# The fourth stage's MLP of a graph network in units of four blocks, with the first scatters worked in between

### What is the reference?

```python
def layernorm(x): return (x - mean(x)) / sqrt(var(x) + 1e-5)

# third: messages over edges, then a dense part for each node
h = relu(concat([edge_attr, x[src], x[dst]]) @ W1 + b1)
h = relu(h @ W2 + b2)
dh = segment_sum(h @ W3 + b3, dst) / count[:, None]
hv = layernorm(x + dh) * g1 + beta1
dh = relu(hv @ Wd1 + bd1) @ Wd2 + bd2
x = layernorm(x + layernorm(hv + dh) * g2 + beta2)

# fourth: rows of the target, weighted and summed by the source
h1 = segment_sum(weight[:, None] * x[dst], src) / (degree[:, None] + 1e-6)
x = layernorm(x + concat([x, h1]) @ W_last)
```

### Which lines change?

The seven looped groups become 13 units of four blocks, written out in 19 steps. In step n unit n has its first norm, unit n-2 its second and unit n-3 its third; their roots are taken together, by a square root on ScalarE and a few steps on VectorE in place of GpSimd's powers. The units are double buffered. From the seventh step on, twelve of the scatter's 208 batches run between the units, batch by batch, on one PSUM bank for the spread (7), one for the picked rows (2) and one for the merge (3); the rest go as before, with two banks each. `table_x` is stored unit by unit, and each half of windows is loaded when the units that it needs have landed. W3's bias is added to X in one pass ahead of the third layer's edges and taken from beta2; gain and shift of the first norm go into Wd1, bd1, bd2 and a diagonal matrix, in the setup. The removed functions stand above; the added core:

```diff
...
+        def blocks_in(u):
+            return len(unit_blocks(u)) if 0 <= u < UNITS else 0
+        def norm_sets(n):
+            sets = [(k, u, blocks_in(u)) for k, u in ((0, n), (1, n - 2), (2, n - 3))]
+            return [(k, u, c) for k, u, c in sets if c]
+        def norm_columns(n):
+            sets = norm_sets(n)
+            return sets[0][0] * UNIT, sets[-1][0] * UNIT + sets[-1][2]
...
+            for m in range(LAST_HALVES):
+                for u in range(0 if m == 0 else 2 * m + 1, 2 * m + 3):
+                    sp.wait_ge(t_ready[3], u + 1)
+                    sp.dma_start(unit_rows(table_x, u), unit_of(X, u)).then_inc(t_stored[3], 16)
+                sp.wait_ge(t_stored[3], 16 * (2 * m + 3))
+                load_last(m // 2, m % 2)
+            with sp.Fori(LAST_HALVES // 2, ITERATIONS) as i:
                 for b in range(2):
                     load_last(i, b)
...
+            def normalised(to, source, n, k, u):
+                z = n % 2
+                for j in range(blocks_in(u)):
+                    c = k * UNIT + j
+                    last = nc.scalar.activation(to[:, j, :], source[:, j, :], ACT.Identity,
+                                                bias=m_shift[z][:, c:c + 1], scale=m_rstd[z][:, c:c + 1])
+                return last
+            def hidden(u):
+                act.wait_ge(ffn_product, u)
                 for h in range(4):
+                    act.wait_ge(hid_product, 4 * u + h + 1)
+                    w = P * blocks_in(u)
+                    nc.scalar.activation(HD[h][:, 0:w], bank(4 + h % 2)[:, 0:w], ACT.Relu,
+                                         bias=ebd1[:, h:h + 1]).then_inc(hid_ready, 1)
+            def mixed_batch(t):
+                return t // 4, t % 2, (t // 2) % 2, t, t % 2
+            def mlp_step(n):
+                z = n % 2
+                if norm_sets(n):
+                    lo, hi = norm_columns(n)
+                    act.wait_ge(var_made, 1 + 2 * LAST_HALVES + n + 1)
+                    nc.scalar.activation(m_sd[z][:, lo:hi], m_var[z][:, lo:hi], ACT.Sqrt).then_inc(sd_made, 1)
+                    act.wait_ge(root_ready[3], n + 1)
+                if blocks_in(n):
+                    normalised(A_in[n % 2], A_in[n % 2], n, 0, n).then_inc(v_ready, 1)
+                if 0 <= n - LAG - 1 < MIXED:
+                    weigh(*mixed_batch(n - LAG - 1), 2)
+                if blocks_in(n - 2):
+                    normalised(Y[n % 2], Y[n % 2], n, 1, n - 2).then_inc(z_ready, 1)
+                if blocks_in(n):
+                    act.wait_ge(turned[3], n + 1)
+                    if n >= 2:
+                        act.wait_ge(ffn_product, n - 1)
+                    w = P * blocks_in(n)
+                    nc.scalar.copy(XT_in[n % 2][:, 0:w], bank(1)[:, 0:w]).then_inc(acc_set[3], 1)
+                if blocks_in(n - 3):
+                    normalised(unit_of(X, n - 3), Y[(n - 3) % 2], n, 2, n - 3).then_inc(t_ready[3], 1)
+                if blocks_in(n):
+                    hidden(n)
+                if 0 <= n - LAG - 1 < MIXED:
+                    if n == LAG + 1:
+                        act.wait_ge(row_index, 1)
+                    evacuate_r(*mixed_batch(n - LAG - 1), 3)
...
                 step(nc.vector.tensor_tensor(vec[:, VB3, :], vec[:, VB3, :], bank(5)[:, 0:P], ALU.add))
+                nc.vector.tensor_tensor(vec[:, VBD2, :], vec[:, VBD2, :], vec[:, VBE1, :], ALU.add)
+                nc.vector.tensor_tensor(vec[:, VBE2, :], vec[:, VBE2, :], vec[:, VB3, :], ALU.subtract)
+                nc.vector.tensor_tensor(diag_g1[:], ident[:], vec[:, VG1, :], ALU.mult)
+                nc.vector.tensor_copy(stage[:, P:3 * P], bank(5)[:, P:3 * P]).then_inc(setup_dloc, 1)
+                dve.wait_ge(setup_tr, 3)
+                nc.vector.tensor_tensor(ebd1[:], ebd1[:], blocks_of(bank(4), P, 4)[:, :, 0], ALU.add)
+                step(nc.vector.tensor_scalar(EWd1[:], EWd1[:], stage[:, P:P + 1], None, ALU.mult))
...
+            step(nc.vector.tensor_tensor(X[:], X[:], over(vec[:, VB3, :], BLOCKS), ALU.add))
             dve.wait_ge(q_product, UNITS)
             step(nc.vector.memset(acc[:], 0.0))
...
+            def spread_alone(t):
+                par = t % 2
+                dve.wait_ge(l_dst, t + 1)
+                if t >= 2:
+                    dve.wait_ge(m_product, t - 1)
+                nc.vector.tensor_scalar(OT[par][:].rearrange("p a b -> p (a b)"), bank(7), iop[:, 0:1], None,
+                                        ALU.is_equal).then_inc(l_ot, 1)
+            def equal_alone(t):
+                par = t % 2
+                dve.wait_ge(l_bc, t + 1)
+                if t >= 2:
+                    dve.wait_ge(r_product, t - 1)
+                nc.vector.tensor_tensor(ET[par][:], blocks_of(bank(7), P, BATCH),
+                                        along(srcF[:, t * BATCH:(t + 1) * BATCH]), ALU.is_equal).then_inc(l_eq, 1)
+            def unit_statistics(n, k, source, u):
+                for j in range(blocks_in(u)):
+                    last = nc.vector.bn_stats(m_stats[n % 2][:, k * UNIT + j, :], source[:, j, :])
+                return last
+            def mean_and_residual(u):
+                dve.wait_ge(product[3], u + 1)
+                if u >= 2:
+                    dve.wait_ge(turned[3], u - 1)
+                for j, node in enumerate(unit_blocks(u)):
+                    last = nc.vector.scalar_tensor_tensor(A_in[u % 2][:, j, :], bank(0)[:, j * P:(j + 1) * P],
+                                                          cinv[:, node:node + 1], X[:, node, :], ALU.mult, ALU.add)
+                last.then_inc(product_read[3], 1)
+                dve.wait_ge(product_read[3], u + 1)
+            def ffn_and_bias(u):
+                n = blocks_in(u)
+                dve.wait_ge(ffn_product, u + 1)
+                if u >= 2:
+                    dve.wait_ge(t_ready[3], u - 1)
+                nc.vector.tensor_tensor(Y[u % 2][:, 0:n, :], blocks_of(bank(6), P, n), over(vec[:, VBD2, :], n), ALU.add
+                                        ).then_inc(ffn_read, 1)
+                dve.wait_ge(ffn_read, u + 1)
+            def scale_and_residual(u):
+                y = Y[u % 2][:, 0:blocks_in(u), :]
+                dve.wait_ge(z_ready, u + 1)
+                step(nc.vector.tensor_tensor(y, y, over(vec[:, VG2, :], blocks_in(u)), ALU.mult))
+                step(nc.vector.tensor_tensor(y, y, unit_of(X, u), ALU.add))
+                step(nc.vector.tensor_tensor(y, y, over(vec[:, VBE2, :], blocks_in(u)), ALU.add))
+            def mlp_step(n):
+                z = n % 2
+                if blocks_in(n):
+                    mean_and_residual(n)
+                    last = unit_statistics(n, 0, A_in[n % 2], n)
+                if 0 <= n - LAG - 1 < MIXED:
+                    spread_alone(n - LAG - 1)
+                if blocks_in(n - 2):
+                    ffn_and_bias(n - 2)
+                    last = unit_statistics(n, 1, Y[n % 2], n - 2)
+                if blocks_in(n - 3):
+                    scale_and_residual(n - 3)
+                    last = unit_statistics(n, 2, Y[(n - 3) % 2], n - 3)
+                if norm_sets(n):
+                    step(last)
+                    for k, u, c in norm_sets(n):
+                        for j in range(c):
+                            last = nc.vector.bn_aggr(m_mv[z][:, k * UNIT + j, :], m_stats[z][:, k * UNIT + j, :])
+                    step(last)
+                    lo, hi = norm_columns(n)
+                    v, y, a = m_var[z][:, lo:hi], m_y[:, lo:hi], m_a[:, lo:hi]
+                    nc.vector.tensor_scalar(v, m_mv[z][:, lo:hi, 1], EPS, None, ALU.add).then_inc(var_made, 1)
+                if 0 <= n - LAG - 1 < MIXED:
+                    equal_alone(n - LAG - 1)
+                if norm_sets(n):
+                    dve.wait_ge(sd_made, 1 + 2 * LAST_HALVES + n + 1)
+                    inverse_root(y, a, v, m_sd[z][:, lo:hi])
+                    step(nc.vector.scalar_tensor_tensor(m_rstd[z][:, lo:hi], a, 1.5, y, ALU.add, ALU.mult))
+                    nc.vector.scalar_tensor_tensor(m_shift[z][:, lo:hi], m_mv[z][:, lo:hi, 0], -1.0, m_rstd[z][:, lo:hi],
+                                                   ALU.mult, ALU.mult).then_inc(root_ready[3], 1)
+            dve.wait_ge(e_added, STEPS)
+            for n in range(MIXED + LAG + 1):
+                mlp_step(n)
...
+            def mean_product(u):
+                pe.wait_ge(product_read[3], u)
+                for j, node in enumerate(unit_blocks(u)):
+                    last = mm(bank(0)[:, j * P:(j + 1) * P], acc[:, node * P:(node + 1) * P], EW3[:],
+                              start=True, stop=True)
+                last.then_inc(product[3], 1)
+            def turn_input(u):
+                pe.wait_ge(v_ready, u + 1)
+                pe.wait_ge(acc_set[3], u)
+                for j in range(blocks_in(u)):
```

(187 more changed lines are left out.)

33 lines of the change are left out of this document (3 added, 30 removed).

### Where does the old version spend its time?

How to read it: one execution, slowest core, us unless ns; L and a number is a source line. 1 busy time by engine, 2 the same in 40 slices (tenths; PEclk the granted TensorE clock), 3 DMA queues, 4 the chain that set the end, 5 groups by cost and what they waited for, 6 DMA issues and landing times.

```text
span 6228.3 us, 87926 instructions
## 1 busy us (share of the span) xinstructions
PE 3963.4 (64%) x21107; PEld 3320.2 (53%) x21109; DVE 2970.4 (48%) x6786; ACT 1028.9 (17%) x3122; POOL 4490.6 (72%) x4210
## 2 busy tenths in 40 slices
PE   3343434565656555555568888888866666666664
PEld 3333334565656533333358888888544444444443
DVE  6555556555555555556555555555631111111114
ACT  2222223000000100000021111111322222222222
POOL 7777775777777677777756777776148888888884
PEclk6656556656565655655579999999865555555556
DMA  4111112111111211111134555554035555545554
GB/s 158 53 52 53 53 52 61 52 52 52 52 52 52 65 52 53 53 53 53 53 89 146 152 152 151 151 152 136 12 52 73 70 73 70 73 69 73 69 73 103
DMA packets 553804, 484.84 MB, mean 78 GB/s; under 512 B 101081, under 2 KB 480345, under 8 KB 553762
## 3 DMA queue, kind: packets, MB, share of 16 engines
q0 software_dynamic: 226304, 272.90, 21.7%
q1 hardware_dynamic: 321074, 208.24, 11.3%
q10 hardware_dynamic: 6384, 3.21, 0.2%
HBM read 399.56 MB, written 84.39 MB: 78 GB/s over the span
## 4 chain that ended last, share of the span: by engine, by line
DMA 31%; POOL 23%; PE 22%; issue 16%; DVE 4%; ACT 2%; ACTq 1%; DVEq 1%; another core or an unknown queue 0%; POOLq 0%; SPq 0%
POOL space L535 18%; DMA sums<-R,RX 17%; DMA space<-table,IX 8%; PE ps L1408 8%; POOL sums L589 4%; DMA space<-in_x,IX 4%; PE ps L1558 3%; PE ps L1559 3%; PE ps L1568 2%; PE ps L1577 2%; DMA space<-table_p,IX 2%; PE ps L1557 2%; ACT space L637 2%; DVE acc L1004 1%; PE ps L1545 1%
## 5 line engine op out<-in xcount | busy, mean ns | idle before, releaser
L535 POOL DMA_INDIRECT space<-table,IX x1664 | 1583.9, 952 | 576.1 <-issue 512.9
L1408 PE MATMUL ps<-space 128*128 128x128 f32 x4992 | 1140.7, 421 | 1099.3 <-ACT space L637 563.9
L1408 PEld LDWEIGHTS ps<-space 128*128 128x128 f32 x4992 | 1066.7, 325 | 1167.9 <-issue 877.7
L589 POOL DMA_INDIRECT sums<-R,RX x832 | 1287.7, 1548 | 277.7 <-issue 228.6
L1004 DVE TENSOR_TENSOR acc<-acc,ps 128x128 f32 x2496 | 717.0, 287 | 900.4 <-PE ps L1408 639.6
L535 POOL DMA_INDIRECT space<-table_p,IX x832 | 784.9, 943 | 353.6 <-issue 285.0
L535 POOL DMA_INDIRECT space<-in_x,IX x832 | 789.1, 948 | 258.5 <-issue 252.7
L1657 PE MATMUL ps<-Mw,ET 128*128 128x128 f32 x1664 | 428.3, 438 | 492.9 <-ACT Mw L839 492.9
L1310 DVE TENSOR_TENSOR ET<-ps,srcF 128x512 f32<-128x512 f32 x208 | 143.9, 692 | 1180.4 <-PE ps L1657 1166.0
L1657 PEld LDWEIGHTS ps<-Mw,ET 128*128 128x128 f32 x1664 | 367.9, 326 | 552.9 <-ACT Mw L839 413.5
L615 ACT COPY IX<-srcI 128x8 int32 (+1 forms) x418 | 81.3, 195 | 2717.9 <-DMA space<-table,IX 1977.9
(11 more groups left out here) (201 smaller groups left out, 5665.3 us busy)
## 6 DMA issues: line engine op xcount, KB each, us to landing
space<-in_edge_attr_t SPq DMA_DIRECT2D x104, 512.0 KB
space<-table_q SPq DMA_DIRECT2D x832, 64.0 KB
space<-table_x SPq DMA_DIRECT2D x832, 64.0 KB
space<-table,IX POOLq DMA_INDIRECT x1664, 2.5
space<-in_x,IX POOLq DMA_INDIRECT x832
space<-table_p,IX POOLq DMA_INDIRECT x832
sums<-R,RX POOLq DMA_INDIRECT x832, 3.3
sums<-zeros SPq DMA_DIRECT2D x30, 320.0 KB, 4.7
```

The costliest lines, as they stand in the source:

```text
L535: pool.indirect_dma_start(G[b][:, j, :], None, table, bass.IndirectOffsetOnAxis(ap=IX[b][:, j:j + 1].bitcast(u32), axis=0),).then_inc(gath ...
L589: pool.indirect_dma_start(sums_d[table], bass.IndirectOffsetOnAxis(ap=RX[q % 2][:, j:j + 1].bitcast(u32), axis=0), R[q % 2][:, j, :], None ...
L1408: last = mm(bank(2 * b, 2)[:, j * P:(j + 1) * P], rows[:, j, :], O[b][:, j, :], start=True, stop=True)
```

### How fast was the old version?

| | before |
|---|---|
| median of three runs | 6224.09 us (6220.82 to 6238.45) |
| the profiled execution's own time | 6230.57 us |
| its span | 6228.3 us |
| first copy of the MLP starts | 4365.09 us |
| last store of `table_x` on the chain of waits starts | 4580.36 us, 2.97 us |
| first copy into R on the chain starts | 4597.39 us, 0.49 us |
| first transfer of a scatter on the chain starts | 4601.09 us |
| TensorE busy, share of the span | 3963.4 us, 64% |
| GpSimd busy, share of the span | 4490.6 us, 72% |

### What did the forecast say?

GpSimd's fixed-rate scatters were taken to set the pace once fed by a TensorE-bound MLP: 55 us gained by the sixth batch, some 5 us given back, 50 us left. Forecast 6174 us, 8 in 10 between 6128 and 6210.

### What happened to the run time?

The kernel now needs 1.3% less time.

The changed kernel took 6148.74 us (median of four runs, 6147.48 to 6148.95); the kernel before, in four runs, 6225.22 us (6220.82 to 6238.45). The ratio is 0.9873, with a 95% interval of 0.9856 to 0.989: 76.5 us less. The two profiled executions differ by a little more, 6228.3 us of span before and 6146.4 after, 81.9 us, because the profiled one of before (6230.57 us) lies above its median.

A forecast was written before the change was run, and what follows sets the result against it.

The forecast's parts named there:

- The path: MLP stretch before the first scatter: scatter rate stays, only its start and feed change; 55 us gained by the sixth batch.
- the step's length: MLP steps: 13 us of TensorE per unit of four blocks, with waits 14 to 15 us a step without a batch.
- its gain is mostly covered: MLP: one root chain replaces the GpSimd powers but feeds the same TensorE, so it gains little; no size given.
- a batch's price in a step: Steps 7 to 12: two products, about 2 us apiece, and two small broadcasts make 19 to 20 us a step.
- the sixth batch: Last batch beside the units: ready near 4,583 us, where before it would be ready in effect at 4,638 us.
- the refill: Pipeline behind batch 12: with the last units' stores and the added pass over X, gives back some 5 us.
- The diagonal product: MLP on TensorE: the residual's identity pass becomes a full product, at about even cost.
- The 0.334 us ahead of each scatter: GpSimd's scatter stage: 1.548 us a scatter plus this gap, 1.88 us; a batch of four takes 7.53 us.
- The added pass over X: Counted with the last units' stores and the pipeline's refill as giving back some 5 us together.
- The way to slower: MLP steps: TensorE idles, clock falls to 0.50, steps take 20 and 29 us, time 6,250 us; slower had chance 0.04.

### Why was the prediction right, and its gain too small?

The forecast was 6174 us, 50 us less than before; measured were 6148.74 us, inside its range of 6128 to 6210. The path was right. Several steps were sized too long, all in the same direction, and the range was wide enough for it.

**The main cause.** The measured gain of 76.5 us comes in two nearly equal parts. With the MLP in units and one root chain, but with no batch between the units, the kernel took 6189.39 us, 38.8 us less than the kernel before beside it (6228.23); the batches between the units brought the other 40.7 us, to 6148.74 (together 79.5, since the kernel before beside it took 3.0 us longer than in the first comparison). In the traces: GpSimd's scatters run at about 1.86 us each in both kernels, set the pace of the stage behind the MLP, and began 124 us earlier (4599.12 to 4475.12 us); 38.3 us of that were given back in gaps while the first eight batches shared their steps with units, and 3.4 us over the rest.

**Right: the path.** The prediction said that only the scatters' start and their feed count, and that the early batches come slower than GpSimd could take them. The seven gaps before the first batches' scatters show that, and so does the run with the batches two steps later, whose eighth batch and last scatter came 9 us later in its profiled execution.

**Wrong: the step's length, and what sets it.** The prediction read TensorE's 185 busy microseconds out of 235 as the bound, put a step without a batch at 14 to 15 us, and said that one root chain feeds the same TensorE, "so its gain is mostly covered". Steps without a batch took 12.37 us, and the chain of waits over one of them has no TensorE row: the step is a ring of ScalarE and VectorE. With the root chain split in three again the kernel took 6199.78 us, 51.0 us more than with one. In the profiled executions about 7 us of that arose ahead of the MLP; the rest is the added chains, the added roots' place in ScalarE's queue, and a clock of 0.50 that followed TensorE's longer waits. A step at a clock of 1.00, with no TensorE row in its chain of waits, grew by 1.92 us (to 14.29), so the one chain was not covered; how much of the gain it carries isn't shown. A high busy share was taken for a bound, without the chain of waits over the same stretch, which in the kernel before already held GpSimd's powers and VectorE's norms and passes and no TensorE row (4417 to 4486 us), though some 11 us in each 24 of it have no cause in the profile.

The Trainium skill bears on this in VectorE: DVE Perf Modes, section "The TRN2 errata — SBUF-src ops pay a fixed extra latency per instruction": "a single large tile pays it once; many small tiles pay it per-tile." The traces agree: the root's multiply steps took 0.163 us on 4 columns, in the run with three chains, and 0.171 us on the merged 12.

**Mis-sized: a batch's price in a step.** The prediction put a step with a batch at 19 to 20 us; the six of them took 15.0 us on average (from the square root at 4458.88 to that at 4548.65 us). That is the largest miss of the sum: 28 of the 35 us by which the sixth batch came earlier than forecast lie in these six steps (90 us in place of 118). It took the batch's products at about 2 us for eight passes, the price at the lower clock; they took 0.89 us. In these steps TensorE is in the chain, as this piece of the changed kernel's chain of waits shows, from one unit's hidden products (L1652) over the merge (L1723), the products back, the picked rows (L1713), the next unit's mean (L1633), VectorE's residual (L1283) and spread (L1259) and the batch's second broadcast (L1677) to the next hidden products, 14.3 us later:

```profile
4482.99 3.88 PE ps L1652 x8
4486.87 0.89 PE ps L1723 x8
...
4492.38 0.89 PE ps L1713 x8
4493.27 0.91 PE ps L1633 x8
...
4494.21 1.14 DVE space L1283 x4
...
4496.24 0.66 DVE OT L1259
...
4496.95 0.39 PE ps L1677
...
4497.33 3.02 PE ps L1652 x6
```

So the sixth batch was on GpSimd at 4548.03 us, not 4,583, and 88 us ahead of the kernel before, not 55. The steps behind the units, the refill and the slightly slower pace took back 6 us of this until the last scatter, where 5 had been allowed.

**Smaller terms.** The diagonal product was taken as about even with the identity pass; it took 20.4 us in all against 15.2. The 0.334 us ahead of each scatter hold the 21.85 us ahead of the first one; without it they are 0.308, and the scatters came every 1.856 us, not 1.88.

**The added pass over X** cost next to nothing: it takes 6.69 us on VectorE, but the last addition of the third layer's edges ended only 2.6 us later in the profiled execution (4367.54 against 4364.90 us). The pass lies in a wait of VectorE's: from the row index made ahead of it to the clearing of the sums behind it pass 18.2 us, where the kernel before, without the pass, has 19.3.

**The way to slower,** by which dependent steps drop TensorE's clock to 0.50 and cost 20 and 29 us, didn't come: the clock was 1.00 over the steps without a batch, with TensorE busy for 49.6 of 60 us. In the six steps with a batch it was 0.92; it fell to 0.50 for some 3 us in four of them, and in three of these the eight hidden products took 5.3 to 5.4 us in place of 3.9. Added up like the forecast, seven steps of 20 and six of 29 us would have given about 6,270 us, not the 6,250 named.

What was not settled: how the first part, the MLP in units, splits up. In the profiled executions 10.0 us of it are the last store and window load, which no longer lie between the last norm and the first picked rows, and the MLP itself is 37.7 us shorter. At a clock of 1.00 in both, seven blocks took 24.3 us before (GpSimd's roots at 4440.18 and 4464.43 us) and four blocks 12.37 without a batch; over 49 blocks that would be 18 us, an estimate. The other 20 would lie in the two stretches at 0.50, the opening and the end. No run held the clock alone, or GpSimd's powers alone.

### What carries over to other kernels?

When one engine's fixed-rate stage follows a dense one, feed it from inside the dense stage even if it starves: here each batch lengthened a step by 2.6 us on average and took 7.4 us of scatters off the end. Several small statistics in one chain cost hardly more than one of them (0.171 us a step on 12 columns, 0.163 on 4), and a ring of two engines sets a pipelined step even beside an engine that is busy for 80% of it; read the chain of waits over one period before trusting a busy share. Price products at the clock of the stretch that they will stand in, not of the one they come from.

### What was unexpected of the hardware?

TensorE's clock has two levels, 2.4 GHz (1.00) and 1.2 GHz (0.50). Inside the dense MLP of the kernel before it fell twice for about 20 us; in the new one it stayed up over the steps without a batch and fell for some 3 us at a time behind them. Stretches of before, then of after; the first busy time is TensorE's, and the granted clock is the third number from the end:

```profile
4395.00:4405.00 10.00, 10.00 (x44) 8.15 (x43) 0.00 (x0) 0.00 (x0) 0.00 (x0) 0.57 0.01 2
...
4515.00:4525.00 10.00, 9.28 (x36) 5.38 (x35) 9.17 (x32) 3.93 (x7) 1.68 (x2) 0.89 0.00 0
4525.00:4535.00 10.00, 10.00 (x39) 8.11 (x39) 7.54 (x26) 3.61 (x8) 1.48 (x1) 0.50 0.16 46
```
```profile
4447.00:4457.00 10.00, 7.87 (x39) 4.44 (x37) 7.04 (x22) 7.49 (x17) 0.00 (x0) 1.00 0.23 66
...
4467.00:4482.00 15.00, 13.73 (x78) 9.81 (x77) 9.09 (x40) 9.07 (x23) 5.96 (x4) 0.89 0.34 68
```

Before the first long fall TensorE had stood idle for most of the MLP's opening (busy 3.14 of 10 us from 4375 to 4385) and then worked (9.28 of the next 10); before the second it had been busy for 9.28 of 10 us. In the new kernel the opening was slow too (0.69 from 4377 to 4387 us), the clock then stayed at 1.00 to 4467, though TensorE was less busy (7.87 of 10 us from 4447 to 4457). Ahead of the fall at 4468 us it had stood idle for most of 2 us (busy 0.18 from 4465 to 4467), but it did so at 4495 too (busy 0.12 of 2) without a fall. Eight passes took 1.09 us at the higher level and 2.00 at the lower one in the kernel before. Why it fell, and why for longer in the kernel before, was not tried.
